# Transposing the feed-forward net's row blocks by DMA instead of on TensorE

### Which function is being tuned?

```
xn = layernorm(x)                                   # x: 4 x 4096 x 1024, float32
x + attention_block(xn) + ffn(xn)

def ffn(x):                                         # 8 experts, H = 1024, I = 4096
    expert_idx = argmax(softmax(x @ Wr.T))          # one expert per token
    for e in range(8):
        mask = (expert_idx == e)[:, None]
        inter = inter + mask * gelu(x @ W1[e] + b1[e])
    y = inter @ Wo + bo + x
    return layernorm(y) * gamma + beta
```

### What does the change do?

The DMA engines turn each gathered block: ScalarE issues a DMA transpose from `xe` into one of two new SBUF tiles `xs` (`se_turn_block`), and its copy into `xeT` reads `xs` instead of PSUM. The transposes on TensorE and the PSUM tiles `xp` are gone. In the feed-forward net the issue stands ahead of the GELU of hidden tile 6, 14 or 22 and the copy where it was, behind the GELU of tile 12, 20 or 28. In the output projection the issues stand at tiles 8, 9 and 10, the copies at 10, 11 and 12 in place of 11, 12 and 13. Completion is told by two semaphores; the gather of block b waits for the transpose of block b-3. The two new tiles take the place of one weight slot, so the ring has seven slots.

```diff
+NW = 7
@@
-        w1r += [sb(st_b, f"w1r{j}", 2048, BF16) for j in range(4, 8)]
+        w1r += [sb(st_b, f"w1r{j}", 2048, BF16) for j in range(4, NW)]
+        xs = [sb(st_b, f"xs{j}", D, BF16) for j in range(2)]
@@
-        xp = [ps(pa, f"xp{j}", 1024, BF16) for j in range(2)]
@@ def gp_gather_xe(ge, b):
             if b >= 3:
-                ge.wait_ge(f_T, b - 2)
+                ge.wait_ge(f_T[(b - 3) % 2], 16 * ((b - 3) // 2 + 1))
@@ def gp_weights(ge, k):
-            if k >= 8:
-
-                ge.wait_ge(f_Z, 2 * (k - 8) + 2)
+            if k >= NW:
+
+                ge.wait_ge(f_Z, 2 * (k - NW) + 2)
             ge.indirect_dma_start(
-                out=w1r[k % 8][:, :], out_offset=None, in_=w1bf[:, :],
-                in_offset=bass.IndirectOffsetOnAxis(widx[:, k:k + 1], 0)).then_inc(f_w[k % 8], 16)
+                out=w1r[k % NW][:, :], out_offset=None, in_=w1bf[:, :],
+                in_offset=bass.IndirectOffsetOnAxis(widx[:, k:k + 1], 0)).then_inc(f_w[k % NW], 16)
@@
-        def te_block_in(te, b):
-            te.wait_ge(f_g[b % 3], 16 * (b // 3 + 1))
-            if b >= 2:
-                te.wait_ge(f_X, b - 1)
-            for kc in range(8):
-                ins = te.transpose(xp[b % 2][:, kc * 128:(kc + 1) * 128],
-                                   xe[b % 3][:, kc * 128:(kc + 1) * 128], idb[:, :])
-            ins.then_inc(f_T, 1)
@@ def te_ffn(te, first):
-                    if ic % 8 == 4 and ic // 8 >= 1 and ic // 8 - 1 < len(ins_b):
-                        te_block_in(te, ins_b[ic // 8 - 1])
@@ the output projection on TensorE
-                if 10 <= tt < 13:
-                    te_block_in(te, tt - 10)
@@
+        def se_turn_block(se, b):
+
+            se.wait_ge(f_g[b % 3], 16 * (b // 3 + 1))
+            if b >= 2:
+                se.wait_ge(f_X, b - 1)
+            se.dma_start_transpose(out=xs[b % 2][:, :].rearrange("p (k r) -> p k r", r=128),
+                                   in_=xe[b % 3][:, :]).then_inc(f_T[b % 2], 16)
+
         def se_block_in(se, b):
-            se.wait_ge(f_T, b + 1)
+            se.wait_ge(f_T[b % 2], 16 * (b // 2 + 1))
             view = xeT[:, 0:8 * XR].rearrange("p (k r) -> p k r", r=XR)
-            src = xp[b % 2][:, :].rearrange("p (k r) -> p k r", r=128)
+            src = xs[b % 2][:, :].rearrange("p (k r) -> p k r", r=128)
@@ def se_ffn(se, first):
+                    if ic % 8 == 6 and ic // 8 < len(ins_b):
+                        se_turn_block(se, ins_b[ic // 8])
                     se_gelu(se, e, ic)
@@ the output projection on ScalarE
-                if 11 <= tt < 14:
-                    se_block_in(se, tt - 11)
+                if 8 <= tt < 10:
+                    se_turn_block(se, tt - 8)
+                if 10 <= tt < 13:
+                    se_block_in(se, tt - 10)
+                if tt == 10:
+                    se_turn_block(se, 2)
```

More of the change, by code:

```diff
@@ L481, in build @@
         f_g = [sem(f"f_g{j}") for j in range(3)]
-        f_T = sem("f_T")
+        f_T = [sem(f"f_T{j}") for j in range(2)]
         f_X = sem("f_X")
-        f_w = [sem(f"f_w{j}") for j in range(8)]
+        f_w = [sem(f"f_w{j}") for j in range(NW)]
         f_Z = sem("f_Z")
@@ L497, in build @@
         f_sc = [sem(f"f_sc{j}") for j in range(3)]
-        f_all = [f_li, f_lp, f_ix, *f_g, f_T, f_X, *f_w, f_Z, f_G, f_Y, f_Ye, f_x, f_xa, f_be, *f_rb, *f_xg,
+        f_all = [f_li, f_lp, f_ix, *f_g, *f_T, f_X, *f_w, f_Z, f_G, f_Y, f_Ye, f_x, f_xa, f_be, *f_rb, *f_xg,
                  f_vs, f_sq, f_o, *f_sc]
@@ L585, in pool_order @@
             at = pe_times()
-            todo = [(at["Z", 2 * (k - 8) + 1], ("W", k)) for k in range(8, NE * 16)]
+            todo = [(at["Z", 2 * (k - NW) + 1], ("W", k)) for k in range(NW, NE * 16)]
             todo += [(at["T", b - 3] + 1.0, ("XE", b)) for b in range(3, NBLK)]
@@ L820, in _ @@
                 ge.wait_ge(s_w1c[j], 64 * 32)
-            for k in range(8):
+            for k in range(NW):
                 if k >= 4:
@@ L866, in te_hidden @@
             if ic % 2 == 0:
-                te.wait_ge(f_w[k % 8], 16 * (k // 8 + 1))
+                te.wait_ge(f_w[k % NW], 16 * (k // NW + 1))
             if z >= 2:
@@ L872, in te_hidden @@
                 ins = te.matmul(zp[z % 2][:, 0:CAPS[e]],
-                                w1r[k % 8][:, kc * 256 + (ic % 2) * 128:kc * 256 + (ic % 2 + 1) * 128],
+                                w1r[k % NW][:, kc * 256 + (ic % 2) * 128:kc * 256 + (ic % 2 + 1) * 128],
                                 xeT[:, lo:lo + CAPS[e]],
@@ L895, in te_ffn @@
                 outs = [(b, ic) for b in blocks_of_step(e) for ic in range(32)]
-                ins_b = loads_of_step(e)
                 for ic in range(32):
                     te_hidden(te, e, ic)
-                    if ic % 8 == 4 and ic // 8 >= 1 and ic // 8 - 1 < len(ins_b):
-                        te_block_in(te, ins_b[ic // 8 - 1])
                     for b, oc in outs[ic * len(outs) // 32:(ic + 1) * len(outs) // 32]:
@@ L1270, in _ @@
                     ins.then_inc(f_lp, 1)
-                    for b in range(3):
-                        te_block_in(te, b)
                     te_ffn(te, False)
+        def se_turn_block(se, b):
[4 more added lines that the diff above has]
+                                   in_=xe[b % 3][:, :]).then_inc(f_T[b % 2], 16)
         def se_block_in(se, b):
-            se.wait_ge(f_T, b + 1)
+            se.wait_ge(f_T[b % 2], 16 * (b // 2 + 1))
             view = xeT[:, 0:8 * XR].rearrange("p (k r) -> p k r", r=XR)
-            src = xp[b % 2][:, :].rearrange("p (k r) -> p k r", r=128)
+            src = xs[b % 2][:, :].rearrange("p (k r) -> p k r", r=128)
             e = next(r for r in range(NE) if BASE[r + 1] > 128 * b)
@@ L1418, in _ @@
                     for b in range(3):
+                        se_turn_block(se, b)
                         se_block_in(se, b)
```

### What did one profiled run look like?

The page is one execution under the profiler, slowest core; times in us unless marked ns, Lnnn a source line. Parts: engine busy times, 40 slices in busy tenths (PEclk is TensorE's granted clock), DMA queues, the critical chain, the costliest instruction groups (busy, mean ns, idle before and its releaser), DMA issues.

```text
span 1700.3 us, 43911 instructions; the slowest of 8 cores (1690.6 to 1700.3 us)
## 1 busy us (share of the span) xinstructions
PE 1605.8 (94%) x16133; PEld 965.8 (57%) x16133; DVE 820.1 (48%) x1532; ACT 1274.6 (75%) x1490; POOL 577.9 (34%) x875
## 2 busy tenths in 40 slices
PE   4889999999999999999999998999899999999995
PEld 3665655564565565565555564454666666666662
DVE  5732444664343353453452453467355454546644
ACT  4769999999999999999999999996533332332220
POOL 3433333333333223223222222342444344444310
PEclk8989999999999999999999999999999999999998
DMA  8527668657656556556555558986876566665621
GB/s 233 191 39 138 132 123 146 135 94 117 95 88 93 76 74 93 76 77 89 77 75 75 77 75 151 164 163 201 263 275 216 195 204 219 210 208 189 194 104 48
DMA packets 66805, 233.37 MB, mean 137 GB/s; under 512 B 14944, under 2 KB 17632, under 8 KB 57376
## 3 DMA queue, kind: packets, MB, share of 16 engines
q0 software_dynamic: 51328, 181.72, 51.9%
q1 hardware_dynamic: 14688, 48.44, 9.0%
q10 hardware_dynamic: 576, 0.32, 0.1%
HBM read 293.34 MB, written 96.99 MB: 230 GB/s over the span
## 4 chain that ended last, share of the span: by engine, by line
PE 75%; ACT 14%; issue 4%; DVE 4%; DMA 2%; another core or an unknown queue 0%; ACTq 0%; DVEq 0%; SPq 0%; POOL 0%; POOLq 0%
PE accAB L1104 18%; PE zp L872 14%; PE yp L885 13%; ACT P L1389 13%; PE sc L1093 11%; PE fbAB L984 8%; PE fbAB L991 4%; PE yp L1248 2%; DMA xt<-xseq 2%; PE fbAB L933 1%; PE fbAB L1148 1%; PE yp L912 1%; PE fbAB L940 1%; DVE V L1544 1%; DVE tiny L1556 1%
## 5 line engine op out<-in xcount | busy, mean ns | idle before, releaser
L1389 ACT ACTIVATE P<-sc,tiny 128x1024 bf16<-128x1024 f32 x1024 | 1031.6, 1218 | 11.1 <-PE sc L1093 10.8
L1104 PE MATMUL accAB<-P,V 64*128 64x512 bf16 x4096 | 619.9, 376 | 6.0 <-issue 1.6
L772 POOL DMA_DIRECT2D w1bf<-w_c x512 | 252.4, 494 | 605.7 <-ACT P L1389 600.9
L1093 PE MATMUL sc<-QT,KT 64*128 64x512 bf16 x2048 | 404.0, 378 | 23.1 <-ACT P L1389 16.4
L1298 ACT ACTIVATE hT<-zp,b1s 128x256 bf16<-128x256 f32 (+6 forms) x256 | 118.0, 462 | 234.5 <-PE zp L872 206.7
L872 PE MATMUL zp<-xeT,w1r 128*128 128x256 bf16 (+6 forms) x2048 | 274.8, 279 | 4.5 <-ACT hT L1298 4.4
L1104 PEld LDWEIGHTS accAB<-P,V 64*128 64x128 bf16 x4096 | 225.1, 93 | 79.9 <-issue 29.3
L885 PE MATMUL yp<-wo,hT 128*128 128x512 bf16 x1024 | 257.7, 379 | 0.0
L872 PEld LDWEIGHTS zp<-xeT,w1r 128*128 128x128 bf16 x2048 | 199.6, 98 | 88.0 <-issue 5.6
L1093 PEld LDWEIGHTS sc<-QT,KT 64*128 64x128 bf16 x2048 | 124.8, 93 | 207.9 <-issue 186.3
L984 PE MATMUL fbAB<-xnT,wqkv 64*128 64x512 bf16 (+1 forms) x1664 | 223.0, 335 | 0.8 <-DVE V L1544 0.6
(11 more groups left out here) (200 smaller groups left out, 1220.2 us busy)
## 6 DMA issues: line engine op xcount, KB each, us to landing
w1bf<-w_c POOLq DMA_DIRECT2D x512, 128.0 KB, 3.4
xt<-xseq SPq DMA_DIRECT2D x32, 512.0 KB, 4.6
xr<-xseq SPq DMA_DIRECT2D x16, 512.0 KB, 5.4
wo2bf<-wo_c POOLq DMA_DIRECT2D x64, 128.0 KB, 3.3
wo<-wo2bf SPq DMA_DIRECT2D x16, 512.0 KB, 6.4
res_scr<-rt SPq DMA_DIRECT2D x13, 512.0 KB, 5.1
xn_scr<-xo SPq DMA_DIRECT2D x16, 256.0 KB, 4.6
wqkv<-wq_c POOLq DMA_DIRECT2D x8, 256.0 KB, 4.4
```

Source lines behind the costliest of these rows:

```text
L772: ge.dma_start(out=w1bf[k * 128 + 32 * j:k * 128 + 32 * (j + 1), :], in_=w1_h[k][32 * j:32 * (j + 1)]).then_inc(s_w1c[k % 4], 16)
L1093: ins = te.matmul(sc[n % 2][:, h * 512:(h + 1) * 512], KT[g % 2][h * 64:(h + 1) * 64, c * 128:(c + 1) * 128], QT[g % 2][h * 64:(h + 1) * 6 ...
L1104: return te.matmul(acc[h][:, :], V[(n // 128) % 2][lo:lo + 64, c * 192 + h * 64:c * 192 + h * 64 + 128], P[n % 7][lo:lo + 64, h * 512:(h + ...
L1389: se.activation(out=P[n % 7][:, :], in_=sc[n % 2][:, :], func=AF.Exp, bias=negm[g % 2][:, :], scale=0.125).then_inc(s_P, 1)
```

### How fast was the old version?

| what | value |
|---|---|
| time, median of 3 runs | 1701.54 us (1701.24 to 1702.82) |
| the profiled execution: its time | 1701.96 us |
| the profiled execution: span of its slowest core | 1700.3 us |
| TensorE (PE) busy | 1605.8 us, 94% |
| ScalarE (ACT) busy | 1274.6 us, 75% |
| VectorE (DVE) busy | 820.1 us, 48% |
| GpSimd (POOL) busy | 577.9 us, 34% |
| bytes moved by DMA | 233.37 MB |

### What happened to the run time?

Slower: a run takes 1.6% more time than it did.

| | before | after |
|---|---|---|
| time | 1701.39 us median of 4 (1701.24 to 1702.82) | 1725.12, 1728.03 and 1731.93 us |
| ratio, with its 95% interval | | 1.0157 [1.0131, 1.0182] |
| profiled execution: its time, span of its slowest core | 1701.96, 1700.3 us (core 3) | 1725.12, 1723.5 us (core 2) |

The change costs 1.6%, some 26.6 us. One more execution of the changed kernel was disturbed (1962.16 us, four cores at a granted clock near 0.81); it is left out, as are those of every kernel that were slowed in this way.

What follows compares the result with a forecast made beforehand. It took TensorE to bound the feed-forward stage and summed 3.9 + 4.0 + 3.6 + 1.5 - 7.7 = 5.3 us slower, 1706.8 us, range 1693 to 1729 us.

Steps and rivals of the forecast that it cites:

- a transpose that lands later than its use: The case held by the upper end of the range, 1729 us; the sum has no term for it.
- taking the transposes off TensorE: Feed-forward stage: each block's eight transposes hold TensorE 0.45 us; removing them for 17 blocks saves 7.7 us, all on the path.
- each issue holds ScalarE for 2.5 us: ScalarE's queue, every block: an estimate, off by half either way, costing 3.9, 4.0 and 3.6 us in three stretches.
- charged with 3.6 us: From the second expert on: a GELU may be 2.2 us late before TensorE waits, so twelve blocks cost 12 x 0.3 us.
- 3.9 and 4.0 us: ScalarE: output projection, three issues of 7.5 us less 3.6 us idle; first expert, two blocks at 2.5 less 0.5 us.
- the wait for the transposed block is otherwise hidden: Feed-forward stage: six hidden tiles, about 11 us, between issue and use should hide the wait for the transposed block.
- 1.5 us cover the crowded DMA engines and the missing slot: Around the first expert: DMA engines 0.90 busy, a slot less and transposes between the weights add 1.5 us.
- The other side: Issues of 1 us or less fit ScalarE's idle time except in the first expert: near 1695.5 us; chance of faster 0.35.

Runs made afterwards that it cites:

- the late loads: The changed kernel with the loads of second bias, gamma and beta waiting until block 4 was copied: 1722.81 us, ratio 1.0118 to the kernel before.

### Why was the prediction right in direction and far off in size?

It forecast 5.3 us slower, 1706.8 us; the kernel came out 26.6 us slower, near 1728 us, at the upper end of the range of 1693 to 1729 us. The prediction said what that end was for, a transpose that lands later than its use, but its sum held nothing for it. The direction came out right for another reason than the one that the sum gave.

**The main cause.** Early transposes, those of the second and the fifth block (blocks 1 and 4) above all, land long after ScalarE needs them, because their many small packets share the DMA engines with the large packets of the weights. For each block a DMA transpose sends 1,056 packets, nearly all of them of 256 bytes, on average 66 for each of the 16 DMA engines. When other queues have work waiting, each queue gets about the same number of packets through: in the kernel that turned only the first three blocks on TensorE, in 6 us of the first expert, the transpose, the weights and SyncE's queue passed 279, 275 and 279 packets, of 0.07, 1.00 and 1.05 MB. At that pace a block of 256 KB takes 1,056 / 279 x 6 = 22.7 us, an estimate; that block took 21 us from its first packet to its landing. Around the start of the feed-forward net the weights (and SyncE's stores and loads) mostly have work waiting, and the results are due earlier than that: on the slowest core ScalarE was ready to copy block 4 9 us after its issue, and block 0 14 us after. It stood still for them, 14 us for block 4 alone, and TensorE behind it: +15.3 us in the output projection and +15.3 us in the first expert. When, in the kernel with blocks 0 to 2 on TensorE, only half of block 4 was sent through the DMA transpose and the other half left out, the first expert shrank from between 52.6 and 57.1 us to between 42.7 and 48.7 us, which a backlog of bytes can't explain. With blocks 0 to 4 left on TensorE both losses vanish and the kernel is faster than before, ratio 0.9965 [0.9935, 0.9995]. The Trainium skill, page "DMA: Bandwidth & Descriptors", section "Queues, rings and completion order", says that each DMA engine goes round the queues that have work, a packet at a time. The equal counts of the trace agree with that. The same section of the Trainium skill reckons about 9 to 17 descriptors to a packet. Whether a packet of the trace is one such descriptor, and how many make up one turn, the counts can't tell.

**That taking the transposes off TensorE gives 0.45 us a block: right where it could act.** Twelve blocks are turned after the first expert, 12 x 0.45 = 5.4 us; that stretch shrank from 430.5 to between 425.0 and 425.8 us. For the first five blocks the gain of 2.3 us drowned in the waits; with the weights held back until the first three blocks had landed, the output projection took 36.6 to 37.2 us against 37.4.

**That each issue holds ScalarE for 2.5 us, 11.5 us beyond its idle time in all: wrong in its size and in its place.** The median issue was recorded at 1.25 us, and the stretch after the first expert, charged with 3.6 us, lost nothing at all. In the output projection a single issue took 7.90 us on the slowest core, while the DMA engines were full; a core without any such issue lost nearly as much there (52.2 us against 52.7). What the prediction booked as ScalarE's time in the output projection and the first expert, 3.9 and 4.0 us, stands where a wait for the landing cost 15.3 us each.

**That the wait for the transposed block is otherwise hidden: the step that failed.** The prediction put six hidden tiles, about 11 us, between issue and use, and took that to be enough without pricing the landing. Eleven microseconds is the steady part, where a block passed in about 2 us and it held. In the first expert a hidden tile takes one microsecond, so six tiles are 6 us (9 us with the stalls between them), and block 4 took 21.5 to 23.4 us to land on seven of the eight cores; even the 11 us would not have hidden it. In the output projection there are no hidden tiles in between at all, only two token tiles; block 1 took 18.5 to 25.5 us there, and half of the loss arose.

**That 1.5 us cover the crowded DMA engines and the missing slot: the term that was mis-sized.** The engines' busy share of 0.90 was read, but as a small surcharge on bytes; 0.26 MB beside 7 MB looks like nothing. What counted here was packets, not bytes, and the term stands for some 30 us. The missing slot is not what made it: by itself it changed the kernel's time by a ratio of 1.0005 [0.9982, 1.0028], and the mean span of the cores by some 1.7 us.

**The other side, that with an issue of 1 us or less the kernel ends near 1695.5 us.** By the prediction's own terms that case comes to 1701.5 - 7.7 + 1.5 + 2 x 0.5 = 1696.3 us, so 1695.5 is 0.8 us off. The issues were nearly that cheap, and the kernel was still slower: their length was not what mattered. Only without the five early transposes did it come near, 1698.4 us.

### What carries over to other kernels?

Reckon a DMA by the packets it sends and by the queues that are busy beside it: small packets next to large ones got equal turns here, not equal bytes, and the transfer landed at the pace of its neighbours' packets (a block of 1,056 packets took 21 us from its first packet on; without the weights it landed 3.7 us after its issue). A DMA that replaces work of an engine belongs where the other queues run empty now and then, or must be issued that much earlier. One kernel can use both ways: TensorE while the weights catch up, and DMA in the steady part. Take the time between issue and use from the stage in which each one stands.

### What did the runs show of the hardware that was not expected?

- Queues with work share the DMA engines in about equal numbers of packets, whatever their size: 90 and 90 for two queues in the changed kernel; 279, 275 and 279 for three when the first three blocks were turned on TensorE; less evenly, 310, 234 and 242, when the loads of bias, gamma and beta came late.
- A DMA transpose of 128 x 1024 bfloat16 landed 3.7 us after its issue without weights beside it. With them, in the changed kernel, it took 18.5 to 25.5 us for block 1 on all cores and 21.5 to 23.4 us for block 4 on seven cores, but 9.9 us for block 4 on core 3 and at most 12 us for block 3 on every core.
- With full engines the first packet of a transpose passed about 4 us after its issue, and without weights about 1 us after it. Why, no run here shows.
- An issue of it takes 1.25 us of ScalarE's sequencer in the median, and took 7.90 and 8.25 us on two cores while the engines were full (8.56 and 6.48 us on two cores with the late loads). Why those took so long no run here shows.
- The granted clock of TensorE was 0.72 on average in 15 us in which it worked 1.85 us and waited for the rest, so between its two levels of 1.2 and 2.4 GHz, and 0.80 in the 13 us behind; over the ten hidden tiles after the wait a matmul took 150 ns instead of 129.
